# Expert hidden values computed transposed from stationary weights, with a per-tile weight copy on VectorE

## The diff under test

The rows are now the moving operand and 128 x 128 pieces of the input weights are stationary, so that hidden values come out transposed and go to the output matmuls as they are. VectorE first copies the tile's expert weights, found by a register, into one of two fixed buffers `W1t`. The transposes of the hidden tile, the `HT` copies and their banks are gone; the output has two banks; output(j) moves one step earlier on TensorE.

```diff
@@ -1074,14 +1074,12 @@
         Xg = sb("rows_gathered", [P, NGB, D])
         XT = sb("rows_T", [D, 2, P])
         Hd = sb("hidden", [P, 2, FF])
+        W1t = sb("w_in_of_tile", [P, 2, NW, FF])
         Rl = sb("relu", [P, 2, FF]) if gated else None
-        HT = sb("hidden_T", [P, 2, FC, P])
         Yr = sb("rows_out", [P, NYB, D])
         Yl = [w["O"], w["N"] if gated else sb("rows_back", [P, NT, D])]
         Hb = [[ps(f"hidden_ps{n}{i}", [P, FF]) for i in range(2)] for n in range(NW)]
-        NHT = 1 if gated else 2
-        Tb = [ps(f"hidden_T_ps{i}", [P, FC, P]) for i in range(NHT)]
-        Yb = ps("out_ps", [P, D])
+        Yb = [ps(f"out_ps{i}", [P, D]) for i in range(2)]
         Xb = ps("rows_T_ps", [P, P])
         Rbank = ps("router_ps", [P, NQ])
         Rb = Rbank[:, 0:NT * E].rearrange("p (t e) -> p t e", e=E)
@@ -1104,9 +1102,9 @@
             return 16 * (layer * len(range(j % NYB, NS_T, NYB)) + j // NYB + 1)
 
         s_back = [sem(f"rows_back{q}") for q in range(Q)]
-        s_xp, s_xt, s_h, s_act, s_tp, s_ht, s_yp, s_yr, s_x, s_relu = (
-            sem(n) for n in ("rows_T_ps", "rows_T", "hidden_ps", "hidden", "hidden_T_ps", "hidden_T", "out_ps",
-                             "out_rows", "x_added", "relu"))
+        s_xp, s_xt, s_h, s_act, s_yp, s_yr, s_x, s_relu, s_w1 = (
+            sem(n) for n in ("rows_T_ps", "rows_T", "hidden_ps", "hidden", "out_ps", "out_rows", "x_added", "relu",
+                             "w_in_of_tile"))
 
         def sync(sp):
             for q in range(Q):
@@ -1200,25 +1198,20 @@
             def hidden(j):
                 expert[j] = pe.value_load(ej[0:1, j:j + 1], min_val=0, max_val=E - 1)
                 pe.wait_ge(s_xt, j + 1)
+                pe.wait_ge(s_w1, j + 1)
                 wait(pe, s_act, j - 1)
                 for n in range(NW):
-                    last = pe.matmul(Hb[n][j % 2][:], XT[:, j % 2, :],
-                                     W1[:, bass.ds(expert[j], 1), n, :].rearrange("p e f -> p (e f)"), start=True,
-                                     stop=True)
+                    for c in range(FC):
+                        f = slice(c * P, (c + 1) * P)
+                        last = pe.matmul(Hb[n][j % 2][:, f],
+                                         W1t[:, j % 2, n, f], XT[:, j % 2, :], start=True, stop=True)
                 last.then_inc(s_h, 1)
 
-            def hidden_T(j):
+            def output(j):
                 pe.wait_ge(s_act, j + 1)
-                wait(pe, s_ht, j - NHT + 1)
+                wait(pe, s_yr, j - 1)
                 for c in range(FC):
-                    last = pe.transpose(Tb[j % NHT][:, c, :], Hd[:, j % 2, c * P:(c + 1) * P], w["ident"][:])
-                last.then_inc(s_tp, 1)
-
-            def output(j):
-                pe.wait_ge(s_ht, j + 1)
-                wait(pe, s_yr, j)
-                for c in range(FC):
-                    last = pe.matmul(Yb[:], HT[:, j % 2, c, :],
+                    last = pe.matmul(Yb[j % 2][:], Hd[:, j % 2, c * P:(c + 1) * P],
                                      W2[:, bass.ds(expert[j], 1), c, :].rearrange("p e d -> p (e d)"),
                                      start=(c == 0), stop=(c == FC - 1))
                 last.then_inc(s_yp, 1)
@@ -1229,15 +1222,12 @@
             pe.wait_ge(s_w2, 16 * E)
             pe.wait_ge(s_ej, 2)
             hidden(0)
-            for j in range(NS_T + 1):
+            for j in range(NS_T):
                 if j + 2 < NS_T:
                     rows_T(j + 2)
                 if j + 1 < NS_T:
                     hidden(j + 1)
-                if j < NS_T:
-                    hidden_T(j)
-                if j >= 1:
-                    output(j - 1)
+                output(j)
 
         def scalar(act):
             act.wait_ge(s_dve, 2)
@@ -1254,7 +1244,7 @@
                     wait(act, s_act, j - 1)
                     act.activation(Rl[:, j % 2, :], Hb[0][j % 2][:], ACT.Relu).then_inc(s_relu, 1)
                 else:
-                    wait(act, s_tp, j - 1)
+                    wait(act, s_yp, j - 1)
                     act.activation(Hd[:, j % 2, :], Hb[0][j % 2][:], ACT.Gelu).then_inc(s_act, 1)
 
             rows_T(0)
@@ -1350,29 +1340,33 @@
 
             def gate(j):
                 dve.wait_ge(s_relu, j + 1)
-                wait(dve, s_tp, j - 1)
+                wait(dve, s_yp, j - 1)
                 dve.tensor_tensor(Hd[:, j % 2, :], Hb[1][j % 2][:], Rl[:, j % 2, :], ALU.mult).then_inc(s_act, 1)
-
-            def hidden_T(j):
-                dve.wait_ge(s_tp, j + 1)
-                wait(dve, s_yp, j - 1)
-                dve.tensor_copy(HT[:, j % 2], Tb[j % NHT][:]).then_inc(s_ht, 1)
 
             def rows_out_ready(j):
                 dve.wait_ge(s_yp, j + 1)
                 if j >= NYB:
                     dve.wait_ge(s_sc[j % NYB], scattered(j - NYB))
-                dve.tensor_copy(Yr[:, j % NYB, :], Yb[:]).then_inc(s_yr, 1)
-
+                dve.tensor_copy(Yr[:, j % NYB, :], Yb[j % 2][:]).then_inc(s_yr, 1)
+
+            def weights(j):
+                e = dve.value_load(ej[0:1, j:j + 1], min_val=0, max_val=E - 1)
+                wait(dve, s_h, j - 1)
+                dve.tensor_copy(W1t[:, j % 2].rearrange("p n f -> p (n f)"),
+                                W1[:, bass.ds(e, 1)].rearrange("p e n f -> p (e n f)")).then_inc(s_w1, 1)
+
+            dve.wait_ge(s_w, 16 * E)
+            dve.wait_ge(s_ej, 2)
+            weights(0)
+            weights(1)
             if gated:
                 gate(0)
-            for j in range(NS_T + 1):
+            for j in range(NS_T):
                 if gated and j + 1 < NS_T:
                     gate(j + 1)
-                if j < NS_T:
-                    hidden_T(j)
-                if j >= 1:
-                    rows_out_ready(j - 1)
+                if j + 2 < NS_T:
+                    weights(j + 2)
+                rows_out_ready(j)
             if out is not None:
                 for q in range(Q):
                     add(dve, q)
```

## The computation

```python
# layer 0 (moe0)                             # layer 1 (moe1)
h = gelu(x_flat @ w1[eid].T)                 h = relu(xt @ Wg[e]) * (xt @ Wu[e])
y = h @ w2[eid].T                            y = h @ Wd[e]
out = out + w[:, None] * y                   out = sum over e of combine[t, e] * y
```

## Baseline

| what | value |
|---|---|
| time, median of 3 runs | 1680.36 us (1679.5 to 1681.5) |
| the profiled execution: its time / its span | 1686.9 / 1685.2 us |
| TensorE matmul busy | 1352.9 us (80%) |
| VectorE busy | 1119.1 us (66%) |
| ScalarE busy | 869.0 us (52%) |
| GpSimd busy | 853.1 us (51%) |
| granted TensorE clock, mean over the span | 0.892 |
| TensorE / VectorE / GpSimd busy, 1600 to 1661 us (moe1) | 59.17 / 26.75 / 34.13 us of 61 |

### One profiled run, no edit

How to read it: one execution, slowest core, us unless ns; L and a number is a source line. 1 busy time by engine, 2 the same in 40 slices (tenths; PEclk the granted TensorE clock), 3 DMA queues, 4 the chain that set the end, 5 groups by cost and what they waited for, 6 DMA issues and landing times. The chain is left out here.

```text
span 1685.2 us, 28423 instructions
## 1 busy us (share of the span) xinstructions
PE 1352.9 (80%) x8143; PEld 1044.7 (62%) x8146; DVE 1119.1 (66%) x2439; ACT 869.0 (52%) x2065; POOL 853.1 (51%) x972
## 2 busy tenths in 40 slices
PE   5999999583884599999999999775887784637994
PEld 4888988462663499999999999521222233324663
DVE  5767776636335567677677676569999995874444
ACT  4767776441232366667666676565544544721221
POOL 4445554321764466566566566314666663023552
PEclk8999999675997699999999999876989997557997
DMA  3222221321112100000000000100000002020113
GB/s 83 61 62 63 69 63 47 58 84 51 46 44 62 54 19 23 19 20 19 17 21 21 18 18 8 46 0 1 0 1 0 0 0 100 1 75 24 36 39 90
DMA packets 91846, 61.60 MB, mean 37 GB/s; under 512 B 13299, under 2 KB 85881, under 8 KB 91762
## 3 DMA queue, kind: packets, MB, share of 16 engines
q1 hardware_dynamic: 86194, 51.12, 11.2%
q0 software_dynamic: 4992, 9.32, 2.1%
q10 hardware_dynamic: 576, 0.13, 0.0%
HBM read 43.71 MB, written 17.73 MB: 36 GB/s over the span
## 5 line engine op out<-in xcount | busy, mean ns | idle before, releaser
L633 POOL TENSOR_TENSOR x_probs<-x_probs,x_recip_den 128x578 f32<-128x578 f32 (+1 forms) x192 | 213.9, 1114 | 228.2 <-DVE x_recip_den L541 228.2
L1891 POOL TENSOR_TENSOR ss_states_c<-ss_states,ss_c_rows 128x1024 f32<-128x1024 f32 x64 | 151.4, 2366 | 85.8 <-DVE ss_states L1859 77.7
L1809 PE MATMUL ss_y_ps<-ss_states_c,all_ident 128*128 128x512 f32 x256 | 135.2, 653 | 45.0 <-POOL ss_states_c L1891 36.0
L310 PE MATMUL x_probs_T_ps<-all_ident,x_probs 128*96 128x128 f32 (+2 forms) x1152 | 161.1, 277 | 11.6 <-POOL x_probs L633 4.7
L424 ACT ACTIVATE x_probs_T_hi<-x_probs_T_ps 97x768 fp32r<-97x768 f32 x128 | 103.9, 811 | 102.6 <-PE x_probs_T_ps L310 102.6
L560 DVE TENSOR_TENSOR x_probs_T_lo<-x_probs_T_ps,x_probs_T_hi 97x768 fp32r<-97x768 f32 x128 | 122.5, 957 | 49.8 <-ACT x_probs_T_hi L424 47.3
L310 PEld LDWEIGHTS x_probs_T_ps<-all_ident,x_probs 128*96 128x96 f32 (+2 forms) x1152 | 135.7, 138 | 27.0 <-issue 12.2
L1859 DVE TENSOR_TENSOR_SCAN ss_states<-ss_decay,ss_drive 128x1024 f32<-128x1024 f32 x64 | 146.0, 2282 | 0.0
L415 ACT ACTIVATE x_probs<-x_scores,x_neg_max 128x289 f32<-128x289 f32 x256 | 125.8, 500 | 4.5 <-DVE x_neg_max L534 3.0
L275 PE MATMUL x_keys_T_ps<-all_QT,all_M 128*128 (+1 forms) x768 | 110.5, 290 | 13.0 <-PEq L735 6.6
L323 PE MATMUL x_values_ps<-x_probs_T_hi,x_ctx_rows_hi 96*128 96x256 f32 (+1 forms) x384 | 119.1, 310 | 1.2 <-DVE x_probs_T_lo L560 0.8
(11 more groups left out here) (437 smaller groups left out, 3611.9 us busy)
## 6 DMA issues: line engine op xcount, KB each, us to landing
x_ctx_rows<-in_ctx SPq DMA_DIRECT2D x64, 96.0 KB
kv_a<-x_normed_rows SPq DMA_DIRECT2D x64, 96.0 KB
x_ctx_rows<-kv_a SPq DMA_DIRECT2D x64, 96.0 KB
moe1w_w_in_T<-in_moe_w_in_T SPq DMA_DIRECT2D x8, 512.0 KB, 7.3
x_ctx_rows<-in_ctx SPq DMA_DIRECT2D x64, 32.5 KB
kv_b<-x_normed_rows SPq DMA_DIRECT2D x64, 32.5 KB
x_ctx_rows<-kv_b SPq DMA_DIRECT2D x64, 32.5 KB
moe0w_w_in_T<-in_moe_w_in_T SPq DMA_DIRECT2D x8, 256.0 KB, 4.5
```

The costliest lines, as they stand in the source:

```text
L310: last = pe.transpose(Tp[0:rows[c], o // 512, o % 512:o % 512 + P], Pr[:, par(j), r, cols[c]:cols[c] + rows[c]], w["ident"][:])
L633: pool.tensor_tensor(Pr[:, par(j)], Pr[:, par(j)], RD[:, par(j), :].rearrange("p (r o) -> p r o", o=1).to_broadcast([P, 2, KEYS]), ALU.mul ...
L1809: last = pe.matmul(Yp[:, h, :], w["ident"][:], HC[:, i % 2, h, :], start=(n == 0), stop=(n == NS - 1))
L1891: pool.tensor_tensor(HC[:, i % 2], H[:, i % 2], both(cs[:, i % 2, :]), ALU.mult).then_inc(s_hc, 1)
```

## Timing with the edit

The edit cost 0.86% of the run time.

| | before | after |
|---|---|---|
| median | 1680.36 us (1679.5 to 1681.73, 5 runs) | 1696.88 us (1695.99 to 1705.17, 5 runs) |
| profiled execution: time / span | 1686.9 / 1685.2 us | 1705.17 / 1703.4 us |
| granted TensorE clock, mean | 0.892 | 0.895 |

The ratio of the times is 1.0086, 95% interval 1.0066 to 1.0107: slower by 0.9%, some 14 us; the two medians of the table lie 16.5 us apart. It is the sum of a loss in moe1 and a gain in moe0.

What follows compares the result with a forecast made beforehand. The prediction took a series of hidden, relu, gate and copy to bound moe1, and GpSimd moe0. From 1680 us it added 30 (loop) and 5 (clock), subtracted 2 (end) and 13 (moe0): 1700 us, range 1682 to 1724.

Steps and rivals of the forecast that it cites:

- The mechanism: In moe1 hidden, relu, gate and weight copy run in series, since hidden waits for VectorE's copy behind the gate.
- The end: The end of the stage, after moe1's tiles, was to save some 2 us.
- The loop's length: In moe1 a tile in series was to take some 4.15 us, up to 4.8, against about 3.35 before.
- the four handovers: In moe1's series, waits between engines were put at 0.2 us before relu and about 0.2 elsewhere.
- The lost time: In moe1, 38 tiles were to lose about 30 us through the series.
- The price of the copy: VectorE's 128x1024 float32 copy in moe1 was put at the nearest row's 0.69 us, possibly twice that.
- A faster outcome, 1672 us: Copy at half the nearest row, no handovers: moe1 loses 12 us, moe0 gains 18; faster by over 0.2%, chance 0.10.
- 13 us: In moe0 this much of GpSimd's 26.1 us idle before scatters, waiting for output rows, was taken as won.
- GpSimd as the new limit: In moe0 TensorE loses the transposes, and GpSimd's gathers and scatters become the limit.
- The clock: In moe1 TensorE, idle a third of the time, may be granted less clock, lengthening hidden; 5 us allowed.

## Looking back

### Why the prediction was right

Forecast were 1700 us, slower, with a range of 1682 to 1724; measured were 1696.88 us against 1680.36 before. The mechanism was right; that the sum came out 3 us off is in part luck, as several terms erred in opposite directions (see "The end").

**The main cause.** VectorE's weight copy stands behind the gate product in its instruction order, and TensorE's next hidden step needs that copy; so in moe1 each tile runs hidden, relu, gate, copy in series, 4.24 us, where the kernel before ran at TensorE's pace, 3.16 us in its undisturbed tiles and 3.31 on average. The stage from its first to its last relu grew by 33.9 us, against which stand 10.3 us won in moe0. With the copy issued ahead of the gate and nothing else altered, a tile took 2.79 us, the stage shrank by 54.5 us against the changed kernel, and the kernel took 1644.82 us against 1685.14 of the kernel before that was timed beside it.

**The loop's length.** It was put together as 1.78 us for hidden, 0.2 to the relu, 0.60, 0.69, 0.69 for the copy and 0.2 for handovers, 4.15 us. The trace has 2.06 from hidden to relu, then 0.63, 0.76 and 0.79 to the following starts: 4.24 us. Two terms were off and nearly cancel: hidden took 2.02 us after the pause, not the 1.78 of a stream without gaps (1.79 once the wait was gone), and the four handovers took 0.24 us in all, not 0.4. The lost time was put at 30 us and is 33.9.

**The price of the copy.** It was taken from the nearest row, 1,024 elements between SBUF tiles in 0.69 us (that row wrote bf16), with twice that as the upper bound. It took 0.699 us, and the 512 elements of moe0 0.441, so 0.50 ns for each element more; from PSUM, the dropped copy of 512 elements had taken 0.69. The Trainium skill, "VectorE: DVE Perf Modes", section "What auto-detection actually checks", says that an operation with a single source gets the doubled rate of two read ports, with no condition on the type, if source and destination are in SBUF and their outermost dimensions are both even or equal, which a PSUM source rules out. The trace agrees, with 0.441 us from SBUF and 0.69 from PSUM for the same 512 elements. A faster outcome, 1672 us, was put forward in case the copy took half the nearest row and the handovers vanished; neither came. Its working does not quite come out either: the loop's terms, so shortened, leave at most some 10 us of loss in moe1 and not 12.

**In order.** All that the copy itself needed was that hidden of the tile two before was done with the buffer. In the trace that had been so for 5.7 us when the copy began (1587.88 to 1593.54 us), and VectorE stood idle for 2.59 us of it, waiting for the relu; the copy waited for its turn. The Trainium skill's "TensorE: Matmul & The Clock Gate" lists VectorE's queue as strict first-in, first-out in the table of specs at its head. The trace agrees: the copy began 0.07 us after the gate ended, and with the copy issued ahead of the gate TensorE's wait was gone.

**moe0.** 13 us were expected to be won there, from the transposes that go, with GpSimd as the new limit, and without a loop because gelu is ScalarE's. The 13 was an assumed share of GpSimd's 26.1 us of waits. The stage became 10.3 us shorter from first to last gelu, and GpSimd, whose wait for output rows fell from 26.1 to 9.6 us, now issues scatters and gathers back to back at 2.60 us a tile. With the change in this stage alone the kernel took 1668.11 us against 1685.14, and the stage 97.9 us; the stage's own length accounts for 9.6 of those 17 us, and the rest shows in stages that the change does not touch, where single executions differ by several us anyway. That GpSimd is the limit there is read from the trace; no run took work from GpSimd.

**The clock.** Five us were allowed for a lower granted clock in moe1, since TensorE would idle a third of the time. That step failed: TensorE idled 28% of the time, but the granted clock was 1.00 over 1526 to 1678 us. With the weight copy done twice per tile it fell to 0.88 in the stage, and the kernel took 1735.19 us.

**The end.** Behind the last relu 2 us were expected to go, with the last transposes and their copy; 2.8 went. The errors offset one another: 3.9 us too little lost in the loop and 2.7 too much won in moe0, against 5 too much for the clock, 0.8 too little won at the end and 2.6 that went in stages that the change does not touch. Together they make 18.2 us, the difference of the two profiled executions, where 20 were forecast.

### What to carry to other kernels

Taking work off the engine that sets the pace helps only where no new wait takes its place: here the same work gave 0.9% more or 2.5% less than the kernel before, depending on one pair's order on VectorE. When a copy that another engine needs for its next step is added to an in-order engine, put it ahead of the instructions that wait for the current step. If it has to stand behind them, add up the series, here hidden, activation, gate, copy, and compare it with the pace of the busiest engine. Where the profile names a releaser that had ended well before the wait did, look in the timeline for what ended just before it.

### What the hardware showed that was not expected

- **The clock after pauses.** In the changed kernel a pause of about 1.2 us between TensorE's bursts in every tile left the granted clock at 1.00 in moe1. With the weight copy done twice, and pauses of about 1.9 us, it was 0.88 over the stage and 0.69 over one hidden step. Not every such pause did it: from 1600 to 1640 us one hidden step in eight was slowed. In the slowed step that began at 1583.38 us the clock was 1.00 up to 1584.25 and at its lower level from 1584.50, so it fell while TensorE worked and not in the pause.
- **GpSimd beside VectorE's copies.** With the copy ahead of the gate, most of the gathers' instructions on GpSimd ran while VectorE copied, and their mean grew from 974 to 1,111 ns over the stage. In the timeline from 1529 to 1614 us, a copy began 0.33 to 0.45 us after the start of 23 of the 31 gathers; these took 1.15 to 1.27 us and ended 0.12 to 0.14 us after the copy did. The other 8, which no copy met in their first 0.69 us, took 0.97 or 0.98 us. The row with the copy ahead of the gate:

```profile
L1154 POOL DMA_INDIRECT moe_rows_gathered<-moe_in,moe_gather_rows x33 | 36.7, 1111 | 10.1 <-PE moe_rows_T_ps L1196 7.3 <-issue 2.7
```

  and in the changed kernel, where the two do not meet:

```profile
L1154 POOL DMA_INDIRECT moe_rows_gathered<-moe_in,moe_gather_rows x33 | 32.1, 974 | 10.1 <-issue 10.1
```

  The Trainium skill, "Advanced Engine Details and Errata", section "Mode Summary", says that the second SBUF port is shared with GpSimd, so that two-port copies on VectorE and GpSimd's instructions block each other; gathers that end just after the copy fit that. No cost shows here, as TensorE was busy for all of 1522 to 1620 us. But little room is left: one such gather (1.15 us), one scatter (1.02) and the two steps of 0.30 us between them make 2.77 of the tile's 2.79 us, so by this count GpSimd would be the next limit of that kernel.
- **Small stationary pieces cost little.** Sixteen passes of 128 columns, each with its own weight load, took 1.79 us once TensorE ran without gaps, against 1.72 us for the four passes of 512 columns before: 0.07 us a tile.
